# One-hot block rows built eight choices at a time, counts one unit later, semaphores opened at the start

**Profile.** One profiled execution on the slowest core, in us unless ns is written; L12 is line 12 of the kernel. 1 busy time (PEld: TensorE's weight loads), 2 busy tenths in 40 slices (PEclk: granted clock), 3 DMA queues, 4 the chain that ended last, 5 costly groups with the idle time before them and its releaser, 6 DMA issues.

```text
span 1068.9 us, 21934 instructions
## 1 busy us (share of the span) xinstructions
PE 872.8 (82%) x7943; PEld 684.8 (64%) x7943; DVE 691.8 (65%) x2146; ACT 458.4 (43%) x807; POOL 307.1 (29%) x391
## 2 busy tenths in 40 slices
PE   2899946777769999699999936788887768999996
PEld 1788824444558788588888813445444447988885
DVE  5586556879785877674444458788888558444444
ACT  1333304576744336324554401545455533345542
POOL 5572001001405246205666301000000010266641
PEclk9999965999988999799999956989899868999998
DMA  8800000000000001001111020000000010011113
GB/s 235 260 2 1 1 1 1 2 2 2 2 2 1 2 2 31 11 1 38 42 45 40 16 79 1 2 1 2 2 2 1 2 40 1 15 47 42 46 27 121
DMA packets 27734, 31.26 MB, mean 29 GB/s; under 512 B 5999, under 2 KB 20214, under 8 KB 27632
## 3 DMA queue, kind: packets, MB, share of 16 engines
q1 hardware_dynamic: 22640, 20.55, 6.4%
q0 software_dynamic: 4992, 9.32, 3.3%
HBM read 22.51 MB, written 8.26 MB: 29 GB/s over the span
## 4 chain that ended last, share of the span: by engine, by line
PE 58%; DVE 27%; ACT 9%; issue 3%; DMA 1%; POOL 1%; DVEq 0%; SPq 0%; POOLq 0%; ACTq 0%
PE bank L1397 9%; PE banks0to L1359 5%; PE banks0to L814 5%; DVE score_max L1615 5%; PE banks0to L1360 5%; PE banks0to L1361 5%; PE bank L1383 4%; PE banks0to L822 4%; PE bank L833 3%; PE bank L1886 3%; ACT stacks_and_choice L1798 2%; PE banks0to L1866 2%; DVE expert_sum L563 2%; PE banks0to L1871 2%; ACT hidden L1793 2%
## 5 line engine op out<-in xcount | busy, mean ns | idle before, releaser
L1078 DVE TENSOR_TENSOR hidden<-silu_gate,banks0to 128x512 f32<-128x512 f32 x110 | 75.6, 688 | 146.0 <-PE banks0to L1361 144.5
L1811 ACT ACTIVATE normed_T<-banks0to 128x1024 f32<-128x1024 f32 x80 | 82.5, 1032 | 103.4 <-PE banks0to L1871 103.2
L1291 ACT COPY hidden<-bank 128x512 f32<-128x512 f32 x110 | 64.5, 586 | 132.2 <-PE bank L1383 132.2
L1397 PE MATMUL bank<-l_w,hidden 128*128 (+1 forms) x880 | 117.8, 277 | 2.7 <-ACT hidden L1291 2.7
L1397 PEld LDWEIGHTS bank<-l_w,hidden 128*128 128x128 f32 x880 | 110.2, 193 | 13.3 <-ACT hidden L1291 3.7
L1615 DVE TENSOR_REDUCE score_max<-banks0to 128x8 f32<-128x1024 f32 x80 | 97.6, 1220 | 19.8 <-PE banks0to L1871 17.5
L1256 POOL DMA_INDIRECT stacks_and_choice<-l_ffn_normed,v_tokens x78 | 75.6, 970 | 117.9 <-DVE v_tokens L1243 94.0
L1268 POOL DMA_INDIRECT l_ffn_results<-normed_T,v_tokens x78 | 78.3, 1004 | 73.8 <-DVE normed_T L1099 42.9
L563 DVE SCALAR_TENSOR_TENSOR expert_sum<-bank,gate,expert_sum 128x128 f32<-128x128 f32 x224 | 63.0, 343 | 48.8 <-PE bank L833 47.1
L197 POOL TENSOR_TENSOR ln_rstd<-ln_var_eps,minus_half 128x4 f32<-128x4 f32 x24 | 25.4, 1060 | 236.4 <-DVE ln_var_eps L190 236.4
L1285 ACT ACTIVATE silu_gate<-banks0to 128x512 f32<-128x512 f32 x110 | 65.8, 598 | 44.9 <-PE banks0to L1361 42.9
(11 more groups left out here) (281 smaller groups left out, 1906.0 us busy)
## 6 DMA issues: line engine op xcount, KB each, us to landing
l_w<-in_L_ffn_w_e SPq DMA_DIRECT2D x2, 2048.0 KB, 13.5
stacks_and_choice<-l_ffn_results SPq DMA_DIRECT2D x8, 512.0 KB, 5.6
l_w<-in_L_ffn_w SPq DMA_DIRECT2D x1, 2048.0 KB, 10.1
l_ffn_normed<-stacks_and_choice SPq DMA_DIRECT2D x7, 256.0 KB, 2.3
stacks_and_choice<-l_ffn_normed,v_tokens POOLq DMA_INDIRECT x78, 2.6
l_ffn_results<-normed_T,v_tokens POOLq DMA_INDIRECT x78, 2.3
x_tokens<-in_L_attn_x SPq DMA_DIRECT2D x4, 256.0 KB, 3.7
out_x<-x_tokens SPq DMA_DIRECT2D x4, 256.0 KB, 2.3
```

What stands on the lines that cost most here:

```text
L1078: v.tensor_tensor(net.hidden[:, i % 2, :], net.sil[:, i % 2, :], net.bank[2 + i % 2], ALU.mult).then_inc(self.gated.sem, 1)
L1397: ins = mm(net.bank[5 + i % 2][:, 0:D], net.hiddenT[:, i % 2, f, :], w2, start=(f == 0), stop=(f == FT - 1))
L1811: nc.scalar.activation(net.pT[:, i % 2, :, :], net.scores[:, 1], ACT.Exp).then_inc(self.exps.sem, 1)
```

**Old kernel.**

| | us |
|---|---|
| median of 3 runs | 1068.61 |
| lowest and highest | 1068.46, 1072.13 |
| the profiled execution's own time | 1070.65 |
| its span in the trace | 1068.9 |
| mean granted clock of PE | 0.916 |

**Computes.**

```python
x = x + 0.5 * L0_ffn(ln(x))     # stage 0: experts choose tokens, 8 experts
x = x + L0_attn(ln(x))          # stage 1: attention in patches of 20
x = x + 0.5 * L0_ffn(ln(x))     # stage 2
x = x + 0.5 * L1_ffn(ln(x))     # stage 3: tokens choose experts (top 2 of 8)
x = x + L1_attn(ln(x))          # stage 4: causal attention
x = x + 0.5 * L1_ffn(ln(x))     # stage 5: tokens choose experts again
```

```python
probs = softmax(flat @ gate_W.T)              # 2048 tokens x 8 experts
top_v, top_i = top_k(probs, 2)                # two choices of each token
out_e = einsum((silu(x w1_e) * (x w3_e)), w2_e)
routed = sum over the two chosen experts of top_v * out_e
shared = the same with eight small experts of all tokens, as one of width 512
```

**Change tried.** There are three edits.

1. `which_block` and the two products are no longer written for all 32 columns before the first `at_rows`. A new function `in_blocks(r)` writes them for eight columns, right behind `at_rows(r)`. PE waits for both before each group of eight instead of once.
2. `count` stands one unit later on PE, behind `up` of that unit: in stage 3 it moves from the end of unit 1 to behind `up(3)`, in stage 5 from the end of unit 0 to behind `up(2)`.
3. All semaphores are primed before the first stage, on DVE, ACT and PE, ahead of the wait for the constants as well.

```diff
         for r in range(T * TOP // RING):
             at_rows(r)
+            self.in_blocks(dve, chain, r)
             if r + 1 == T * TOP // RING:
                 self.block_experts(dve, chain)
             step(late + 4 + r)
...
-        chain(v.reduce_sum(net.choice_gate[:, :, 0], by_tile[3], AX.X))
-        every = [P, T * TOP, BLOCKS]
-        flat = lambda c: c[:, :, :].rearrange("p t k -> p (t k)").unsqueeze(2).to_broadcast(every)
-        chain.then_wait(v.tensor_tensor(net.which_block, net.block_numbers[:, :].unsqueeze(1).to_broadcast(every),
+        chain.then_wait(v.reduce_sum(net.choice_gate[:, :, 0], by_tile[3], AX.X))
+        unit(3)
+
+    def in_blocks(self, dve, chain, r):
+
+        net, v = self.net, self.net.nc.vector
+        at, every = slice(r * RING, (r + 1) * RING), [P, RING, BLOCKS]
+        flat = lambda c: c[:, :, :].rearrange("p t k -> p (t k)")[:, at].unsqueeze(2).to_broadcast(every)
+        chain.then_wait(v.tensor_tensor(net.which_block[:, at, :], net.block_numbers[:, :].unsqueeze(1).to_broadcast(every),
                                         flat(net.choice_block), ALU.is_equal))
-        unit(3)
-        v.tensor_tensor(net.in_block[:, :, 0, :], net.which_block, flat(net.choice_number), ALU.mult)
-        v.tensor_tensor(net.in_block[:, :, 1, :], net.which_block, flat(net.choice_gate),
+        v.tensor_tensor(net.in_block[:, at, 0, :], net.which_block[:, at, :], flat(net.choice_number), ALU.mult)
+        v.tensor_tensor(net.in_block[:, at, 1, :], net.which_block[:, at, :], flat(net.choice_gate),
                         ALU.mult).then_inc(self.placed.sem, 1)
...
-            if c == 0:
-                pe.wait_ge(self.placed.sem, self.placed.at(0, 1))
             if c % RING == 0:
+                pe.wait_ge(self.placed.sem, self.placed.at(0, c // RING + 1))
                 pe.wait_ge(self.at_row.sem, self.at_row.at(0, c // RING + 1))
...
             if i + 1 < len(self.units):
                 up(i + 1)
+            if i == self.late + 1:
+                count()
...
-            if i == self.late:
-                count()
...
         def _(dve):
             for stage in made:
+                stage.prime_vector(dve)
+            for stage in made:
                 if stage is first_attention:
                     attention_mask(net, dve)
                 stage.vector(dve)
```

More of the change, by code:

```diff
@@ L506, in gates_and_positions, with prime_vector @@
         dve.wait_ge(self.routed.sem, self.routed.at(h, 1))
+    def prime_vector(self, dve):
+        for t in (self.xn, self.logit, self.router_steps, self.picked, self.routed, self.prepared,
+                  self.spread, self.summed, self.added):
+            t.prime(dve)
     def vector(self, dve):
@@ L672, in exponentials, with prime_scalar @@
                                       ).then_inc(self.exps.sem, 1)
+    def prime_scalar(self, act):
+        for t in (self.xnT, self.exps, self.xgT, self.hidden, self.ycopied):
+            t.prime(act)
     def scalar(self, act):
         net, nc = self.net, self.net.nc
-        for t in (self.xnT, self.exps, self.xgT, self.hidden, self.ycopied):
-            t.prime(act)
         if not self.before:
@@ L766, in turn_choice, with prime_tensor @@
         ins.then_inc(self.turned.sem, 1)
+    def prime_tensor(self, pe):
+        for t in (self.xnT_psum, self.logits, self.probT_psum, self.turned, self.gathered, self.bcast,
+                  self.up, self.down, self.combined):
+            t.prime(pe)
     def tensor(self, pe):
@@ L1061, in sync, with prime_vector @@
                          ).then_inc(landed.sem, 16)
+    def prime_vector(self, dve):
+        for t in (self.front.xn, self.front.lower, self.front.logit, self.router_steps, self.selected, self.placed,
+                  self.experts, self.gated, self.out, self.rows_lower, self.at_row, self.indexed, self.added):
+            t.prime(dve)
     def vector(self, dve):
@@ L1271, in gpsimd, with prime_scalar @@
                 fetch(b + FETCHED)
+    def prime_scalar(self, act):
+        for t in (self.front.xnT, self.front.exps, self.act, self.hidT, self.rows_upper):
+            t.prime(act)
     def scalar(self, act):
         net, nc = self.net, self.net.nc
-        for t in (self.front.xnT, self.front.exps, self.act, self.hidT, self.rows_upper):
-            t.prime(act)
         if not self.front.early:
@@ L1313, in scalar, with prime_tensor @@
                 rows_upper(ahead)
+    def prime_tensor(self, pe):
+        for t in (self.front.xnT_psum, self.front.logits, self.counted, self.up, self.turned, self.down, self.rowsT,
+                  self.moved):
+            t.prime(pe)
     def tensor(self, pe):
@@ L1517, in turns, with prime_vector @@
             step(n, n % 2, n + 1 < B, n + 2 < B)
+    def prime_vector(self, dve):
+        for t in (self.xn, self.proj_read, self.parts, self.stacks, self.amax, self.mparts, self.special, self.attended,
+                  self.added, self.vready, self.front_steps, self.max_steps, self.back_steps):
+            t.prime(dve)
     def vector(self, dve):
@@ L1846, in scalar, with prime_tensor @@
         self.turns(act, first, step)
+    def prime_tensor(self, pe):
+        for t in (self.xnT_psum, self.proj, self.stackT, self.stackTm, self.a_scored, self.b_scored, self.pv,
+                  self.pv_tokens, self.oT_psum, self.y):
+            t.prime(pe)
     def tensor(self, pe):
@@ L2274, in _ @@
             for stage in made:
+                stage.prime_scalar(act)
+            for stage in made:
                 stage.scalar(act)
@@ L2278, in _ @@
         def _(pe):
+            for stage in made:
+                stage.prime_tensor(pe)
             for stage in made:
```

27 lines of the change are left out of this document (5 added, 22 removed).

**Outcome.** The kernel now needs 0.96% less time.

The changed kernel takes 1058.51 us (median of seven runs, 1055.33 to 1064.81), the kernel before 1068.61 beside it (1066.94 to 1076.54): a ratio of 0.9904, with a 95% interval of 0.9882 to 0.9926. 10.1 us are gone; 1060.2 were forecast, in a range of 1057.2 to 1064.0. Every ratio in this text is that of the fast runs of both kernels, so it can differ a little from the quotient of the two medians beside it.

The account below looks back on a forecast made before the run. DVE was taken to bound the stretch before a token stage's first moving matmuls, PE what follows. Terms summed to -11.0 us from 1070.65 (1059.65), or -7.8 from 1068.61 (1060.8); forecast 1060.2, range 1057.2 to 1064.0.

Parts of the forecast that it names:

- The heads: Ahead of each token stage's first moving matmuls: writing one-hot rows for eight columns first saves 2.83 us per stage.
- The clock in the second stage: Second token stage's moving matmuls: PE's wait falls from 3.51 to some 1.9 us, the clock holds, -3.19 us.
- The rounds: Between groups of passes: DVE needs 2.67 us beside PE's unit of 2.76, so no loss, 0.09 us to spare.
- The counts: First token stage only: counts one unit later bring `down` earlier and close DVE's gap ahead of `out`, -0.57 us.
- The semaphores: Opening of the first token stage: with semaphores open from the start, `up` and normalising come earlier, -1.7 us, bounds 0 to 1.87.
- rival C: The openings do nothing and the second stage's clock falls anyway: 1064.5 us, or 1062.5 from the median; chance 0.15.
- The start: Program's start: 35 DVE semaphores in a row delay the first statistics from 3.71 to 4.06, +0.35 us.
- The attention stage: First attention stage: statistics no longer start behind thirteen semaphores, -0.23 us.
- The sum: Whole kernel: all terms together -11.0 us from the profiled execution, or -7.8 from a median without clock loss.
- B: Small operations cost 0.69 us like ones over 512 elements, so the rounds become DVE's: 1064.7 us; chance 0.15.
- D: Small operations cost 1.37 us each like long ones, so each of six rounds grows 2.9 us: about 1080; chance 0.04.

Follow-up runs that it names:

- e7: The kernel before, with twelve unused identity matmuls filling PE's wait ahead of the second token stage's first moving matmuls: 1066.17 us, ratio 0.9988.
- e11: The changed kernel, unedited, timed and profiled a second time: 1058.84 us, ratio 0.9906 to the kernel before.
- e5: The changed kernel, with one-hot rows from the second group on written ahead of the wait for the group ahead's matmuls: 1058.87 us, ratio 0.9907.
- e10: The changed kernel, counts moved back, later groups' one-hot rows ahead of the wait, 26 DVE semaphores opened in a first-stage wait: 1059.21 us, ratio 0.9909.
- e2: The kernel before with only the counts moved one unit later: 1070.33 us, ratio 1.0021.
- e4: The kernel before with the split one-hot rows and the later counts, semaphores as before: 1060.00 us, ratio 0.9936.
- e1: The kernel before with only the one-hot rows split into eight columns at a time: 1059.38 us, ratio 0.9923.
- e3: The kernel before with only the semaphores all opened first, on all three engines: 1069.81 us, ratio 1.0010.

**Why the prediction was right, point by point.**

**The heads: right.** -2.83 us each was forecast. Edit 1 alone gives 20.70 - 17.58 = 3.12 in the second stage and 16.13 - 13.99 = 2.14 in the first, where TensorE then arrives last (it has no wait left); with edit 2 the first stage gives 3.61, of 3.40 forecast for both terms. The price of 0.47 from the one row of 312 elements came out at 0.48 to 0.49. The Trainium skill, "VectorE: DVE Perf Modes", section on the errata of TRN2, gives an fp32 operation on two tensors as its elements and about 150 cycles at 0.96 GHz; my estimate by it is 0.48 us for 312, and the trace agrees. Its advice of 512 elements or more was broken here at a gain of 8.2 us.

**The clock in the second stage: the mechanism right, its success partly luck.** The wait became 1.56 (some 1.9 forecast), and the moves fell from 18.69 to 15.91 where the clock held. e7 and the table of the 28 passages show that the idle time is what counts. But "the first stage bore 2.12 us at the full clock" was one passage, and "I expect the clock to hold" was too sure: behind 1.54 to 1.56 us it fell in five of eight, in this stage in two of five (e11 and e5, 17.37 and 17.10). And e7 gains 1.3 and not 3.2 us in the medians. The forecast lay between -11.0, from the profiled execution, and -7.8, from a median that holds no loss; the medians differ by 10.1.
The same instruction behind the same 1.55 or 1.56 us of idle time kept the full clock in one execution and lost it in another (changed and e11). The Trainium skill, "TensorE: Matmul & The Clock Gate", Part 1, says of the clock's rise that its moment varies from run to run; the traces here show it of the fall.

**The rounds: a step that failed.** "I take no loss, with only 0.09 us to spare." VectorE's side of it was right: 2.62 us from the end of the passes to the next load, 2.67 forecast. Wrong was what it was compared with. The unit's 2.76 is how the chain divides a round; TensorE wants the next weights 2.49 us after the last pass, since it loads them ahead. So the cover was some 0.12 us short and not 0.09 long, and each round waits for VectorE by that much: 15.91 against 15.54 of e10 in the second stage, at most 0.7 us for six. The sign set for it, a wait of TensorE for `in_block` in every round, is there, in the rows of the weight loads.

**The counts: the other step that failed.** "-0.57 us, first stage only. The rest of PE's advance is waiting for DVE all the same." The gap went. But that waiting lies ahead of the rounds now, and there it can cost the clock: 18.24 against 15.51 in e2, 17.36 against 15.80 between e4 and e1. The forecast had looked at the clock behind the second stage's wait only. Worth: 1.0021 [1.0007, 1.0035] alone, nothing measurable beside edit 1.

**The semaphores: right in the trace, not found in the time.** The opening is 1.9 us shorter than before's in eight of nine executions that have edit 3 (-1.7 forecast, bound 1.87), and longer in one, where the clock fell as rival C feared. The start costs 0.43 against before (0.35 forecast); the five profiles without edit 3 start at 3.54 to 3.77, the six with all semaphores first at 4.14 or 4.15. The attention stage gains 0.25 (0.23 forecast): its statistics follow the addition to `x_tokens` by 1.70 us instead of 1.95. The net would be some -1.7, and the interval of e3 ends at -1.2 (0.9989): alone, edit 3 is worth less than its stretch shows. Its profiled execution lost 3.20 us in the first stage's moves and saved 1.60 in the second's, against before's; whether the edit makes that fall likelier stays open.

**The sum.** Opening -1.89, from `chosen` to the last move -1.76, second stage -5.88, start +0.43, attention -0.25: -9.35 in the changed kernel's first execution, and -9.2 in its second, where the clock fell elsewhere (-3.11 and -4.42 for the two stages). The medians say -10.1 with an interval of 7.9 to 12.6. Against the same profiled execution -11.0 was forecast: the moves took 1.85 us more than forecast in the first stage and 0.41 more in the second, and the heads and the opening saved 0.67 more. Errors in both directions are part of why the total came close.

**The rivals.** B's price of a small operation (0.69) is refuted, but its mechanism is what happened: the rounds are VectorE's, by 0.12 us each instead of 0.55. C happened in parts and in single executions, and not in the medians. D needed 0.8 us for an operation.

**What to carry to other kernels.**

Split an operation where the other engine waits for its first part only, and price the parts by a row of their size, not by their number. Before moving work out of a wait, ask where the idle time goes: ahead of a long run of matmuls it can cost more than it did ahead of a short one. Take a cover from when the other engine next wants its operand, which for TensorE is the load of the weights, and not from the length of its work in the chain. And where an operand would come with a tenth of a microsecond to spare, write it ahead of a wait that it doesn't need: in e5's trace this took the wait away and cost nothing, even if no time shows it.

**What the runs showed of the hardware that was not expected.**

- The granted clock fell in five of eight passages behind waits of 1.54 to 1.56 us, and held behind a wait of 2.12 once and behind waits of 3.03 to 3.05 in four of five openings. It never fell behind 0.91 or less (13 passages). Read a clock loss from one trace as something that some runs have.
- The code ahead of the first token stage, the same in all kernels but for where the semaphores are opened, took (to the start of the opening, 437.45 in before) between 434.12 (e4) and 441.19 us (e10), in no order by the edits. Two profiled executions differ by several microseconds for this alone, so stages were compared by their own length.
- TensorE's wait for an operand can stand in its weight loads alone: 0.10 us ahead of the load at 907.64, and none in the matmuls' rows, in which sixteen passes then seem to take 1.87 us instead of 1.75.
- Opening a semaphore takes VectorE about 0.094 us (34 steps from 0.8 to 4.0), though its row shows 21 ns.
